# A four-part transformer on one core: stages joined, row-wise prefix sums, wide sums turned into narrow ones, three gather buffers

### What is the reference?

```python
x = L0_attn_x                                                     # (16, 256, 128)
x = _layernorm(x + _L0_attn_ref(x, ...))   # 16 heads of 8, rotary, causal softmax attention
x = _layernorm(x + _L0_ffn_ref(x, ...))    # 8 experts, each token weighted over its best 2
x = _layernorm(x + _L1_attn_ref(x, ...))   # causal attention with Taylor features
x = _layernorm(x + _L1_ffn_ref(x, ...))    # 8 experts, each takes its 512 best tokens

# _L1_attn_ref: phi(x) = [1, x / RRD, x * x / (RD * sqrt 2), x_i * x_j / RD], 16 features a head
kv = jnp.cumsum(k[..., None, :] * v[..., :, None], axis=2)
y = jnp.einsum('bhtD,bhtdD->bhtd', q, kv)
denom = jnp.sum(q * jnp.cumsum(k, axis=2), axis=-1, keepdims=True) + EPS

# _L1_ffn_ref
scores = (jnp.tanh(xf @ gate_w.T) + 1.0) * 0.5
vals, idx = jax.lax.top_k(scores.T, 512)
y = _layernorm(xf[idx], ln_gamma, ln_beta)
h = jax.nn.gelu(y @ fc1 + b1, approximate=True)
out = xf.at[idx].add((h @ fc2 + b2) * vals)
```

### What was edited?

- First projection: two stack batches, not three, come back before its end, and the third is loaded in the attention stage. The constant rows of the later stack buffers are set by ScalarE and GpSimd.
- First expert layer: each sum is taken as tokens x channels, with the activation as the loaded weight, in four products of 128 columns. Two PSUM banks take turns; the copy and the transposes of the sums are gone.
- Second projection: the stacks of two half-batches are loaded before its end.
- Taylor attention: the prefix sums of v are taken once per batch as rows, in three products, kept in SBUF and added on VectorE after the transposes; the denominators use the row number.
- Choice of tokens: the counts and their summing matrix are bf16; the next candidates are prepared while the counts are summed; the last round has one candidate; row finding runs in two halves.
- Second expert layer: it stands in one block with the choice of tokens, with three gather buffers and another order of gathers and scatters.
- Last norm: two groups of two quarters instead of three and one, and another split of tiles over the engines.
- Semaphores are cleared twice in the program.

```diff
...
 CAP = NTOK // E
 ROUNDS = 13
 SLOTA, SLOTB = 16, 32
+YBUFS = 3
+OUT_SPLIT = ((0, 5, 3), (0, 5, 3), (4, 2, 2), (4, 3, 1))
 ROW = C + E
...
-AHEAD = 3
+AHEAD = 2
...
-        phase = ctx.enter_context(Semaphores(nc))
+        phase = consts["semaphores"]
...
                     if c == 2:
-                        sp.wait_ge(s_rows, 4)
-                    if c in (2, 6):
+                        sp.wait_ge(s_rows, 2)
                         for i in range(2):
-                            sp.wait_ge(s_store[(0 if c == 2 else 2) + i], 32)
-                    if c >= 2:
+                            sp.wait_ge(s_store[i], 32)
+                    if 2 <= c < 2 + 2 * AHEAD:
                         load_stacks(sp, (c - 2) // 2, stacks, scratch, s_first, "qk"[c % 2])
...
                 ve.wait_ge(s_crow, 16)
-                for half in half_of:
-                    nc.vector.tensor_copy(stack_rows[1][:, half, :], crow[:, 1:2, :].to_broadcast([P, 2 * BUFS, T])).then_inc(s_rows, 1)
+                nc.vector.tensor_copy(stack_rows[1][:, half_of[0], :], crow[:, 1:2, :].to_broadcast([P, 2 * BUFS, T])).then_inc(s_rows, 1)
...
+                nc.scalar.activation(stack_rows[1][:, 2 * BUFS:3 * BUFS, :], crow[:, 1:2, :].to_broadcast([P, BUFS, T]), ACT.Copy).then_inc(s_rows2, 1)
...
+                nc.gpsimd.tensor_copy(stack_rows[1][:, 3 * BUFS:4 * BUFS, :], crow[:, 1:2, :].to_broadcast([P, BUFS, T])).then_inc(s_rows2, 1)
                 for u in range(2):
...
 
                 def reduce(n):
                     c, e = n // E, n % E
+                    here = [slice(t * P, (t + 1) * P) for t in range(4)]
                     if e == 0:
-                        after(pe, s_dc, c)
                         pe.wait_ge(s_bd, 6)
-                        if c == 0:
-                            pe.wait_ge(s_lc, NCH)
+                        pe.wait_ge(s_wT, c + 1)
                         for part in range(3):
-                            nc.tensor.matmul(ps_d[:, :], bdp[:, part, :], wTp[:, c % 2, :], start=part == 0, stop=False,
-                                             skip_group_check=True)
+                            for t in range(4):
+                                nc.tensor.matmul(ps_sum[c % 2][:, here[t]], wTp[:, c % 2, here[t]], bdp[:, part, :],
+                                                 start=part == 0 and t == 0, stop=False, skip_group_check=True)
                     pe.wait_ge(s_act, n + 1)
-                    nc.tensor.matmul(ps_d[:, :], wd[:, e, :], act[:, n % 2, :], start=False, stop=e == E - 1,
-                                     skip_group_check=True).then_inc(s_dn, 1)
-
-                def turn_sums(c):
-                    pe.wait_ge(s_dc, c + 1)
-                    after(pe, s_wT, min(c + 2, NCH))
                     for t in range(4):
-                        last = nc.tensor.transpose(ps_r[:, t * P:(t + 1) * P], dT[:, t * P:(t + 1) * P], ident[:, :])
-                    last.then_inc(s_dt, 1)
+                        last = nc.tensor.matmul(ps_sum[c % 2][:, here[t]], act[:, n % 2, here[t]], wd[:, e, :],
+                                                start=False, stop=e == E - 1, skip_group_check=True)
...
-                    if e == 2 and c > 0:
-                        turn_sums(c - 1)
                     if e == 5 and c + 1 < NCH:
                         turn_weights(c + 1)
                 for n in (E * NCH - 2, E * NCH - 1):
                     reduce(n)
...
                 def add_residual(c):
-                    ve.wait_ge(s_dt, c + 1)
-                    nc.vector.tensor_tensor(xn[:, 4 * c:4 * c + 4, :], ps_r[:, :].rearrange("p (t c) -> p t c", t=4),
+                    ve.wait_ge(s_dn, E * c + E)
+                    nc.vector.tensor_tensor(xn[:, 4 * c:4 * c + 4, :], ps_sum[c % 2][:, :].rearrange("p (t c) -> p t c", t=4),
                                             xn[:, 4 * c:4 * c + 4, :], ALU.add).then_inc(s_y, 1)
...
-                def copy_sums(c):
-                    act_e.wait_ge(s_dn, E * c + E)
-                    after(act_e, s_dt, c)
-                    nc.scalar.activation(dT[:, :], ps_d[:, :], ACT.Copy).then_inc(s_dc, 1)
...
+def load_slot(sp, u, stacks, scratch, done, names="qk"):
+
+    h0, t0 = UH * (u % 2), T * ((u // 2) % 2)
+    for name in names:
+        st, sc = stacks["qk".index(name)], scratch["qk".index(name)]
+        src = sc[u // 4, :, :, :].rearrange("s (d h) t -> (s d) h t", h=H)[:, h0:h0 + UH, t0:t0 + T]
+        for s0, part, n in SLOT_RUNS[name]:
+            sp.dma_start(st[FD * s0:FD * (s0 + n), u % BUFS1, :, :],
+                         src[FD * part:FD * (part + n), :, :]).then_inc(done, 16)
...
+                    if c == 2:
+                        for n in range(4):
+                            sp.wait_ge(s_store[n], 16)
+                    if 2 <= c < 2 + 2 * AHEAD1:
+                        load_slot(sp, (c - 2) // 2, stacks, scratch, s_first, "qk"[c % 2])
...
+                sp.wait_ge(s_first, 16 * AHEAD1 * NLOAD1)
...
-                sp.wait_ge(s_d, 32)
-                sp.wait_ge(s_w1, 32)
+                for e in range(2, E):
+                    sp.wait_ge(s_ob, e - 1)
+                    sp.dma_start(w[:, e % 2, :], io["w1"][e, :, :]).then_inc(s_w[e % 2], 16)
...
                 for r in range(ROUNDS):
-                    pe.wait_ge(s_cnt, 3 * r + 3)
-                    nc.tensor.matmul(ps_c[:, 0:3], same[:, :], count[:, :], start=True, stop=True).then_inc(s_tot, 1)
+                    n = 3 if r + 1 < ROUNDS else 1
+                    pe.wait_ge(s_cnt, 3 * r + n)
+                    nc.tensor.matmul(ps_c[:, 0:n], same[:, :].bitcast(BF16), count[:, 0:n], start=True, stop=True).then_inc(s_tot, 1)
...
                     for half in range(2):
                         nc.tensor.matmul(ps_i[:, E * k:E * k + E], passed[:, half, k * P:k * P + P], tilew[:, :].bitcast(BF16),
                                          start=k == 0 and half == 0, stop=False, skip_group_check=True)
-                pe.wait_ge(s_hot, SLOTA + SLOTB)
-                for t in range(NT):
-                    here = slice(E * t, E * t + E)
-                    last = nc.tensor.matmul(ps_l[:, 0:T], hot_a[:, t, :, :].rearrange("p a e -> p (a e)"), hot_b[:, :, here], start=t == 0, stop=t == NT - 1)
-                last.then_inc(s_l, 1)
-                pe.wait_ge(s_rows, 1)
+                for half in range(2):
+                    pe.wait_ge(s_hot, SLOTA + HALF * (half + 1))
+                    for t in range(NT):
+                        here = slice(E * t, E * t + E)
+                        last = nc.tensor.matmul(found[half][:, 0:HALF * E], hot_a[:, t, :, :].rearrange("p a e -> p (a e)"),
+                                                hot_b[:, HALF * half:HALF * (half + 1), here], start=t == 0, stop=t == NT - 1)
+                    last.then_inc(s_l, 1)
+                pe.wait_ge(s_rows, 2)
                 for a in range(4):
                     last = nc.tensor.matmul(ps_i[SLOTB * a:SLOTB * a + SLOTB, 0:4 * E], rows[:, :], sel4[:, a, :].bitcast(BF16),
...
+                    step_size = table[:, 4 * r:4 * r + 1]
+                    for j in range(3 if r + 1 < ROUNDS else 1):
+                        v.tensor_scalar(hit[:, j, :], score[:, :], level[:, j:j + 1], 0.0, ALU.is_ge, ALU.add,
                                         accum_out=count[:, j:j + 1]).then_inc(s_cnt, 1)
+                    if r + 2 < ROUNDS:
+                        v.tensor_scalar(base[:, :], table[:, 4 * r + 4:4 * r + 8], level[:, 3:4], None, ALU.add).then_inc(s_st, 1)
+                        done[0] += 1
                     ve.wait_ge(s_tot, r + 1)
-                    step(v.tensor_scalar(flag[:, :], ps_c[:, 0:3], CAP - 0.5, 0.0, ALU.is_ge, ALU.add, accum_out=reached[:, :]))
-                    step(v.scalar_tensor_tensor(thr[:, :], reached[:, :], 0.25 ** (r + 1), thr[:, :], ALU.mult, ALU.add))
+                    if r + 2 < ROUNDS:
+                        step(v.tensor_scalar(flag[:, :], ps_c[:, 0:3], CAP - 0.5, 0.0, ALU.is_ge, ALU.add, accum_out=reached[:, :]))
+                        step(v.scalar_tensor_tensor(level[:, :], step_size.to_broadcast([P, 4]), reached[:, 0:1], base[:, :], ALU.mult, ALU.add))
+                    elif r + 2 == ROUNDS:
+                        step(v.tensor_scalar(flag[:, :], ps_c[:, 0:3], CAP - 0.5, 0.0, ALU.is_ge, ALU.add, accum_out=reached[:, :]))
+                        step(v.scalar_tensor_tensor(thr[:, :], step_size, reached[:, 0:1], level[:, 3:4], ALU.mult, ALU.add))
+                        step(v.tensor_scalar(level[:, 0:1], table[:, 4 * r + 4:4 * r + 5], thr[:, 0:1], None, ALU.add))
+                    else:
+                        step(v.tensor_scalar(reached[:, :], ps_c[:, 0:1], CAP - 0.5, None, ALU.is_ge))
+                        step(v.scalar_tensor_tensor(thr[:, :], step_size, reached[:, 0:1], thr[:, :], ALU.mult, ALU.add))
 
```

(155 more changed lines are left out.)

491 lines of the change are left out of this document (179 added, 312 removed).

### What does the profiler show before the change?

The page is one execution under the profiler, slowest core; times in us unless marked ns, Lnnn a source line. Parts: engine busy times, 40 slices in busy tenths (PEclk is TensorE's granted clock), DMA queues, the critical chain, the costliest instruction groups (busy, mean ns, idle before and its releaser), DMA issues. The chain is left out here.

```text
span 940.1 us, 17909 instructions
## 1 busy us (share of the span) xinstructions
PE 707.0 (75%) x6254; PEld 403.2 (43%) x6254; DVE 552.9 (59%) x1408; ACT 472.9 (50%) x708; POOL 494.9 (53%) x652
## 2 busy tenths in 40 slices
PE   6837999999569999999958839999995423777800
PEld 2413555555333344444424316777773212454500
DVE  6857888888258877777776732344346464121116
ACT  4433767777456666666636745666662500222202
POOL 5833767767344454544524655666664301588741
PEclk9975999999889999999988978999997755799955
DMA  4773463431000000000004679999971510244353
GB/s 143 234 216 59 116 182 98 113 90 27 2 1 1 0 1 0 2 0 1 0 1 134 218 223 177 199 196 187 176 110 52 152 32 4 64 94 95 61 96 105
DMA packets 134982, 86.06 MB, mean 92 GB/s; under 512 B 10864, under 2 KB 131440, under 8 KB 134768
## 3 DMA queue, kind: packets, MB, share of 16 engines
q1 hardware_dynamic: 128112, 79.63, 37.3%
q0 software_dynamic: 5632, 4.33, 3.4%
q10 hardware_dynamic: 1152, 0.98, 0.3%
HBM read 55.02 MB, written 29.49 MB: 90 GB/s over the span
## 5 line engine op out<-in xcount | busy, mean ns | idle before, releaser
L772 POOL TENSOR_TENSOR m_prod<-m_upc,m_gatec 128x512 f32<-128x512 f32 x64 | 99.6, 1556 | 110.7 <-DVE m_upc L602 110.7
L2143 ACT ACTIVATE a_prob<-a_ps_pair 128x1024 f32<-128x1024 f32 x96 | 94.8, 1022 | 59.4 <-PE a_ps_pair L1995 38.3
L2155 POOL TENSOR_SCALAR_AFFINE_SELECT a_prob<-a_prob 128x512 f32<-128x512 f32 (+1 forms) x96 | 75.5, 787 | 58.5 <-ACT a_prob L2143 58.5
L1827 ACT ACTIVATE a_prob<-a_ps_pair 128x1024 f32<-128x1024 f32 x96 | 96.3, 1023 | 16.3 <-PE a_ps_pair L1631 13.6
L1868 POOL TENSOR_SCALAR_AFFINE_SELECT a_prob<-a_prob 128x512 f32<-128x512 f32 (+1 forms) x96 | 75.5, 787 | 45.1 <-ACT a_prob L1827 44.3
L1769 DVE TENSOR_REDUCE a_mx<-a_ps_pair 128x4 f32<-128x1024 f32 x64 | 77.7, 1219 | 22.1 <-PE a_ps_pair L1672 20.5
L707 ACT ACTIVATE m_gate<-m_ps_g,bgu 128x512 f32<-128x512 f32 x64 | 43.9, 686 | 55.0 <-PE m_ps_g L453 54.9
L476 PE MATMUL m_ps_d<-m_act,wd 128*128 128x512 f32 x128 | 65.6, 594 | 2.3 <-DVE m_act L612 2.3
L1341 POOL DMA_INDIRECT m_y<-normed,idx x32 | 31.1, 970 | 68.5 <-POOLq L80 59.1
L453 PE MATMUL m_ps_g<-m_x1T,wgu 128*128 128x512 f32 x128 | 66.1, 598 | 0.0
L455 PE MATMUL m_ps_u<-m_x1T,wgu 128*128 128x512 f32 x128 | 65.4, 592 | 0.0
(11 more groups left out here) (277 smaller groups left out, 1658.0 us busy)
## 6 DMA issues: line engine op xcount, KB each, us to landing
qst<-scratch_q SPq DMA_DIRECT2D x64, 128.0 KB, 4.2
kst<-scratch_k SPq DMA_DIRECT2D x64, 128.0 KB, 4.2
scratch_q<-p_parts SPq DMA_DIRECT2D x16, 384.0 KB, 2.6
scratch_k<-p_parts SPq DMA_DIRECT2D x16, 384.0 KB, 2.6
qst<-scratch_q SPq DMA_DIRECT2D x32, 192.0 KB, 4.8
kst<-scratch_k SPq DMA_DIRECT2D x32, 192.0 KB, 5.4
w<-in_w SPq DMA_DIRECT2D x8, 578.0 KB, 4.0
scratch_q<-parts SPq DMA_DIRECT2D x16, 256.0 KB, 2.5
```

Of the source, the lines that this page charges most:

```text
L772: nc.gpsimd.tensor_tensor(prod[:, n % 2, :], upc[:, n % 2, :], gatec[:, n % 2, :], ALU.mult).then_inc(s_pr, 1)
L1827: nc.scalar.activation(prob[:, r % 6, :], pair[(0, 2, 1)[j]][:, :], ACT.Exp, scale=scale, bias=0.0).then_inc(s_e, 1)
L2143: nc.scalar.activation(prob[:, r % 6, :], pair[r % 2][:, :], ACT.Square, scale=scale, bias=1.0).then_inc(s_e, 1)
L2155: nc.gpsimd.affine_select(out=blk, in_=blk, compare_op=ALU.is_ge, fill=0.0, base=0, pattern=[[0, n], [1, P]], channel_multiplier=-1).then_ ...
```

### How long did it take before?

| what | value |
|---|---|
| time, median of 3 runs | 938.85 us (935.68 to 939.76) |
| profiled execution, its own time | 941.87 us |
| its span | 940.1 us |
| PE, DVE, POOL, ACT busy | 75%, 59%, 53%, 50% of the span |
| 0 to 67 us, first projection | PE 40.91, DVE 49.33, DMA share 0.68 |
| 67 to 256 us, softmax attention | PE 165.90, DVE 144.59, ACT 122.55 |
| 256 to 492 us, first expert layer | PE 205.39, DVE 174.63, ACT 140.11 |
| 492 to 560 us, second projection | PE 48.28, ACT 42.70, DMA share 0.56 |
| 560 to 715 us, Taylor attention | PE 143.29, ACT 94.80, DMA share 1.06 |
| 715 to 795 us, choice of tokens | DVE 49.92, PE 31.50, mean PE clock 0.60 |
| 795 to 910 us, second expert layer | POOL 81.95, PE 71.71, DMA share 0.38 |
| 910 to 940 us, last norm | DVE 17.31, DMA share 0.52 |

### Faster or slower?

Run time went down by 5.7%.

The changed kernel takes 885.71 us (883.75 to 886.90, four runs) beside 939.31 us of the kernel before in the same job: a ratio of 0.9431 with an interval of 0.9394 to 0.9467, so 50 to 57 us less. The profiled execution has a span of 883.0 us (940.1 before).

The account below looks back on a forecast made before the run. The prediction took the kernel as a chain of stages, each bound by something else, such as DMA or TensorE. Stage savings summed to 54 us, of which some 50 were kept: 888 us, range 871 to 906.

Parts of the forecast that it names:

- First expert layer, 9 us predicted: First expert layer: removing copy and turning ends 1.05 us idle per chunk, narrow passes cost no more; about 9 us less.
- The strongest slower case: Narrow products wait for weight loads, 0.5 us per expert, plus DMA cap and contention: about 945 us; chance of slower 0.02.
- 12 us from the prefixes: Taylor attention: six narrow passes per batch cost about 0.4 us per half-batch instead of 1.05; about 12 us less.
- 3 from the slots loaded early: Taylor attention: slots preloaded before the stage give 3 us less.
- the forecast's allowance for overlap: Taylor attention: some of the prefix products' time is overlap already, within the estimate of about 12 us less.
- The feared limit of DMA: Taylor attention: DMA is nearly full there and may cap the prefix gain of about 12 us.
- Choice of tokens, 7 us predicted: Choice of tokens: shorter search rounds, with the last round counted once, give 7 us less.
- The step on the rounds: Search rounds, two taking about 5.2 us: one TensorE pass of 0.3 us and one VectorE step leave each round.
- Second expert layer, 7 us predicted with the shorter start: Second expert layer: the fourth gather fills GpSimd's 6.09 us wait before its first scatter; with the shorter start 7 us less.
- Clearings, 6 us predicted: Stage joints: fewer clearings and barriers save about 1 us at each of six joints, an estimate, 6 us in all.
- First projection, 6 us predicted: First projection's DMA-bound end: one of three stack batches leaves the queue, VectorE copies half the constant rows; about 6 us less.
- Last norm, 4 us predicted: Last norm: VectorE's last tiles, 2.56 us, hold the stores back; finishing halves separately saves about 4 us.

### Why the sum was nearly right and several of its terms were not

The kernel went from 939.3 to 885.7 us because four stages that each had their own limit became shorter: the choice of tokens by 17 us, the Taylor attention by 14, the first expert layer by 10 and the first projection by 8. No single one carries the outcome. Undone one at a time, the old sums of the first expert layer cost 10.6 us of span in their stage, the old prefix sums 8.2, the old search 8.1, the old scoring order 2.8 and the clearings 2.3: 32 of the 57 us of span. The other 25 are read from the two traces alone. The medians of the whole kernel rose by 11.7, 8.7, 12.1, 4.9 and 5.5 us in these runs; the edited stages do not account for what goes beyond. The predicted 888 us came from a sum of 54 us, of which 50 were kept. That it came so near is partly luck: the choice of tokens gave 10 us more than predicted and the softmax attention 4 us out of nothing, while the second expert layer gave 6 us less and the clearings 4.

- **First expert layer, 9 us predicted, 10.1 measured.** The step was that 1.05 us of TensorE's idle time per chunk comes from copying and turning the sums, and that eight narrow passes cost no more than the wide pair. With the old sums alone put back the chunk took 25.16 us again instead of 23.85, and the gap of 1.05 us came back, ended by ScalarE's copy. Eight passes cost 0.91 us by their starts, beside 0.87 for the wide pair; the forecast had 1.03 for both, from a window in which three of the 39 records were 512 columns wide. The strongest slower case, products that wait for their weight loads at 0.5 us per expert, did not come: an expert's usual step went from 2.79 to 2.83 us.
- **Taylor attention, 12 us from the prefixes and 3 from the slots loaded early; measured 8.2 and 5.2, and 0.6 of the joint.** With the old prefixes alone put back, and the early slots kept, the stage took 155.9 us, beside 147.7 after the change and 161.6 before. The forecast sized the old prefix by the busy time of its two groups of products, 17.4 and 10.0 us in 26 half-batches, so 1.05 us per half-batch. But they overlap with their neighbours: by its starts the old prefix takes 0.73 us and the new one 0.34, 12.5 us in 32 half-batches, which the forecast's allowance for overlap came close to. What it left out is that the products beside the prefix grew. A pair of half-batches could give 0.79 us and gave 0.49, since scores, turning and transposes together took 0.29 us more by their starts; why was not isolated. The feared limit of DMA bound little: TensorE was busy 96.2 of 100 us at a DMA share of 1.19, and waited 1.8 us in the stage for late loads. It is not absent, as these waits came to 6.1 us in a run whose only edit lay in another stage.
- **Choice of tokens, 7 us predicted, 17 measured.** The step on the rounds held: one pass instead of two and one VectorE step less. With the old search alone put back it took 33.9 us instead of 25.9. The forecast stopped there and put the rest of the stage at nothing. The scoring became 4.3 us shorter up to the first count. Its products were reordered so that the two of a chunk go to different groups of 32 output partitions, where two take 0.62 us and not 1.05; undoing only that made the scoring 2.8 us longer. By the traces the two sums behind the search brought 0.8 us, the search for the rows in two halves with its split one-hots 2.7 (15.2 to 12.4), and the joined block 1 us between the indices and the first gather; these were not undone alone.
- **Second expert layer, 7 us predicted with the shorter start, 1.1 measured.** The step that failed: that the fourth gather would fill GpSimd's 6.09 us wait before the first scatter at no price. The experts behind it did become faster (85.3 us from the first scatter to the end of the last instead of 90.2), but the first scatter came 25.2 us after the first gather instead of 21.3. With three gathers ahead again, and scatters and gathers then in turn, it came after 22.0 us and the rest took 90.0, so gain and loss both hang on this order. VectorE's start on the second expert's rows came 4.4 us after the recorded end of TensorE's transposes that it waits for. The trace shows that TensorE's signal came late: the semaphore of the transposes and that of the sixteen records behind them rose 0.16 us apart, though this work takes 1.79 us and rises 1.79 us apart with three gathers. In all six traces with four gathers ahead the transposes' semaphore rose 4.0 to 4.9 us after their recorded end, and 2.5 to 2.7 us after GpSimd had issued the last transfer of the fourth gather. In the changed kernel TensorE's last semaphore before that gather rose 0.02 us after its record, with three gathers issued, so a row of gathers alone does not delay it. What holds the signals up is open.
- **Clearings, 6 us predicted, 2.3 measured at four joints.** A joint without clearing is 0.6 us shorter, not 1 us. Of the six joints one kept its clearing, and its idle time rose from 1.67 to 2.11 us; one more went with the joined block, 1 us that stands above with the choice of tokens. It was an estimate without a row.
- **First projection, 6 us predicted, 7.8 measured** with the joint behind it (0.6 us); the stage took 61.2 to 62.3 us in all seven traces with the new start. The idle stretch at its end, which the forecast put down to DMA, went from 8.9 to 4.5 us; the other 3.4 us lie before it. This was not undone.
- **Last norm, 4 us predicted, 2.7 measured.** VectorE's ten tiles in one piece of 2.56 us are gone from the end; the chain now ends with two single tiles of GpSimd of 0.92 and 0.83 us. From the end of the last scatter to the end it is 29.6 to 29.9 us in the seven traces with the new norm, beside 32.6 before. This was not undone.
- **Softmax attention, nothing predicted, 4.2 us measured.** All traces with the new start show 185.1 to 187.6 us there, beside 191.2 in the one trace before, so it seems to belong to the change: 0.6 us is the joint, 1.2 us come before the first exponential, 2.3 us in the loop. Why the loop is faster was not isolated.

The Trainium skill, TensorEngine Tiling (Array Packing), section Tiling Modes, says that tiles of the array work independently and that different ones can load weights and multiply in parallel. This case's trace agrees: two 32-column products in different groups took 0.62 us, in one group 1.05.

### What carries over to other kernels?

Price a group of pipelined products by the distance between the starts of what comes before and behind it, not by the busy time of its records: here that was 0.73 us against 1.05. And look at its neighbours, which can give part of the gain back: here 0.29 of 0.79 us. Read every line of a diff for changes in the order of work, index mappings too: one swapped division and remainder was worth 2.8 us and looked like bookkeeping. Work moved into a wait is free only if nothing that ends the wait is delayed by it; look at what the later step waits for, and at who shares a queue or a buffer with it.

### What did the runs show of the hardware that was not expected?

- Two products of 32 output columns with 32-bit operands, one behind the other, take 1.05 us into the same 32 output partitions and 0.62 us into different ones (granted clock 0.96 to 1.00 in these stretches).
- With sixteen indirect gathers issued in a row VectorE's work on rows that TensorE had transposed started 4.4 us after the recorded end of the transposes; with twelve it started within 0.1 us. TensorE's semaphore itself rose late, 4.0 to 4.9 us after the recorded end in six runs with sixteen and 0.01 us after it with twelve. These six had the first scatter 24.98 to 25.18 us after the first gather.
- A block's end with the clearing of semaphores cost 1.10 to 1.16 us of idle time behind each of the two attention stages, without it 0.55.
